# Gate projection of a bidirectional state-space stage: two 64-row matmul tiles on a tensor and its shifted copy

### Which function is being tuned?

```python
zxbcdt = x @ in_proj                                   # x: layer-normed tokens, 1024 x 64
z, xbc, dt = jnp.split(zxbcdt, [D_INNER, D_INNER + CONV_DIM], axis=-1)   # z: 1024 x 128
xp = jnp.pad(xbc, ((0, 0), (K - 1, 0), (0, 0)))
conv = sum((xp[:, i:i + l, :] * conv_w[:, i] for i in range(K))) + conv_b
xbc = jax.nn.silu(conv)
...
yg = y.reshape(b, l, D_INNER) * jax.nn.silu(z)
```

### What does the change do?

For each half h of the tokens the matmul now reads 64 rows: rows 0 to 63 of `taps` and `w_z` for the first half, rows 64 to 127 for the second, at the column where the shifted copy holds token 512. The weight is copied into both halves of `w_z`, and the memset of `w_z` goes.

```diff
                     for h in range(2):
-                        pe.matmul(take(("z", v, h))[:, :], w_z[:, d, :], src(0, h * HALF, HALF),
+                        rows, start = slice(h * C, (h + 1) * C), PAD + h * (1 + HALF)
+                        pe.matmul(take(("z", v, h))[:, :], w_z[rows, d, :], taps[rows, img, start:start + HALF],
                                   start=True, stop=True).then_inc(s_full, 1)
...
-                for t in (w_z, w_tok, taps, bias_parts):
+                for t in (w_tok, taps, bias_parts):
                     dve.memset(t[tuple(slice(None) for _ in t.shape)], 0.0).then_inc(s_set, 1)
...
-                    dve.tensor_copy(w_z[0:C, d, :], in_proj[0:C, d, 0:D_INNER]).then_inc(s_set, 1)
+                    dve.tensor_copy(w_z[:, d, :], in_proj[:, d, 0:D_INNER]).then_inc(s_set, 1)
...
-N_MEMSET = 10
+N_MEMSET = 9
```

### What does the profiler show before the change?

One profiled execution on the slowest core, in us unless ns is written; L12 is line 12 of the kernel. 1 busy time (PEld: TensorE's weight loads), 2 busy tenths in 40 slices (PEclk: granted clock), 3 DMA queues, 4 the chain that ended last, 5 costly groups with the idle time before them and its releaser, 6 DMA issues. The chain is left out here.

```text
span 2604.4 us, 50059 instructions
## 1 busy us (share of the span) xinstructions
PE 2443.6 (94%) x20488; PEld 1445.4 (55%) x20488; DVE 1672.1 (64%) x2296; ACT 1298.8 (50%) x2048; POOL 1721.3 (66%) x1003
## 2 busy tenths in 40 slices
PE   6999999999999999999999699999999999977888
PEld 3445445455455454454554377777777777753343
DVE  5766666666766666667665356766676666665666
ACT  3545555555555555554555365656665666541110
POOL 3767777777877777777778377777777777740000
PEclk9999999999999999999999799999999999998999
DMA  4000000000000000000000000000000000000000
GB/s 108 1 9 1 1 9 1 9 1 1 9 1 1 9 1 9 1 1 9 1 1 1 18 2 10 10 2 10 2 10 10 2 10 10 2 3 8 17 17 25
DMA packets 6116, 22.98 MB, mean 9 GB/s; under 512 B 1264, under 2 KB 1264, under 8 KB 5888
## 3 DMA queue, kind: packets, MB, share of 16 engines
q1 hardware_dynamic: 5600, 18.45, 2.9%
q10 hardware_dynamic: 288, 1.32, 0.2%
HBM read 11.37 MB, written 4.19 MB: 6 GB/s over the span
## 5 line engine op out<-in xcount | busy, mean ns | idle before, releaser
L436 POOL TENSOR_TENSOR sums<-sums,prob 128x1024 f32<-128x1024 f32 x384 | 922.0, 2401 | 260.3 <-ACT prob L467 229.6
L570 DVE TENSOR_REDUCE half_max<-rows 128x2 f32<-128x1024 f32 x508 | 621.9, 1224 | 360.7 <-PE rows L781 359.5
L467 ACT ACTIVATE prob<-scores 128x1024 f32<-128x1024 f32 x512 | 497.9, 1024 | 411.9 <-PE scores L805 404.6
L820 PE MATMUL o_acc<-prob,v_keys 128*64 128x512 f32 x2048 | 487.1, 597 | 0.0
L1667 POOL TENSOR_TENSOR da_mask<-consts,da_high 128x512 fp32r<-128x512 f32 x256 | 304.5, 1189 | 228.3 <-DVE da_low L1494 132.0
L1667 POOL TENSOR_TENSOR da_mask<-consts,da_low 128x512 fp32r<-128x512 f32 x256 | 295.4, 1154 | 0.0
L820 PEld LDWEIGHTS o_acc<-prob,v_keys 128*64 128x64 f32 x2048 | 142.3, 137 | 255.6 <-issue 228.5
L781 PE MATMUL rows<-k_hi,q_hi 64*128 64x512 f32 x1016 | 232.6, 454 | 20.9 <-DVE half_max L570 20.5
L781 PEld LDWEIGHTS rows<-k_hi,q_hi 64*128 64x128 f32 x1016 | 95.5, 184 | 211.6 <-issue 149.2
L436 POOL TENSOR_TENSOR sums<-prob 128x1024 f32<-128x1024 f32 x64 | 151.8, 2371 | 85.4 <-ACT prob L467 85.4
L1532 DVE TENSOR_TENSOR weights<-bank,g 128x512 f32<-128x512 f32 x256 | 159.2, 683 | 72.2 <-ACT bank L1406 69.4
(11 more groups left out here) (225 smaller groups left out, 3737.5 us busy)
## 6 DMA issues: line engine op xcount, KB each, us to landing
taps<-taps SPq DMA_DIRECT2D x16, 256.0 KB, 2.9
out_dram<-X SPq DMA_DIRECT2D x16, 256.0 KB, 3.1
X<-in_x_dram SPq DMA_DIRECT2D x6, 512.0 KB, 10.5
h_cond<-in_L_conv_q_cond_dram SPq DMA_DIRECT2D x16, 128.0 KB, 2.7
X<-in_x_dram SPq DMA_DIRECT2D x4, 256.0 KB, 4.5
h_cond<-in_L_conv_k_a_cond_dram SPq DMA_DIRECT2D x8, 128.0 KB, 2.6
h_cond<-in_L_conv_k_b_cond_dram SPq DMA_DIRECT2D x8, 128.0 KB, 2.9
mamba_weights<-in_w_mamba_dram SPq DMA_DIRECT2D x1, 977.0 KB, 16.4
```

The source lines that it names most:

```text
L436: pool.tensor_tensor(sums[:, u % 2, :, :], so_far, prob[:, t % RING, :, :], ALU.add).then_inc(s_sum, 1)
L467: act.activation(prob[:, t % RING, :, :], scores[t % 2][:, :, :], ACT.Exp, scale=float(C) ** -0.5).then_inc(s_exp, 1)
L570: dve.tensor_reduce(half_max[:, u % 2, :, i // 2, i % 2], rows_at(p, r)[:, :, :], AX_X, ALU.max).then_inc(s_rows_free, 1)
L820: mm = pe.matmul(o_acc[head_rows(x), :], v_keys[:, 1 - m, b, h * C:(h + 1) * C], prob[:, t % RING, x, :], start=(b == 0), stop=(b == STEPS ...
```

### How fast was the old version?

| | |
|---|---|
| median of 3 runs | 2601.19 us |
| lowest, highest | 2598.02, 2604.4 us |
| profiled execution: time, span | 2606.17 us, 2604.4 us |
| PE busy | 2443.6 us (94%) |
| DVE (VectorE) busy | 1672.1 us (64%) |
| ACT (ScalarE) busy | 1298.8 us (50%) |
| POOL (GpSimd) busy | 1721.3 us (66%) |
| first and last z matmul start | 1474.2 us, 2282.2 us |

### What did the forecast say?

The prediction took PE to set the pace in the second stage, with ScalarE capping the gain. It took 0.55 us a unit times 32, about 17 us, giving 2584 us, range 2573 to 2594 us.

### What happened to the run time?

Change in run time: -0.16%.

| | before | after |
|---|---|---|
| median of 20 runs each | 2601.14 us | 2596.31 us |
| lowest, highest | 2597.41, 2605.43 us | 2594.6, 2601.16 us |
| ratio, 95% interval | | 0.9984, 0.9977 to 0.9991 |
| span of the profiled execution | 2604.4 us | 2594.5 us |
| first z matmul of the first unit to that of the last | 806.7 us | 802.1 us |

The kernel became 4.8 us faster by the medians; the ratio gives 0.16%. The stretch that holds the 32 units became 4.7 us shorter, which is about the whole gain. The two profiled spans differ by more, 9.9 us, as the profiled execution of before, with 2606.17 us, was slower than any of the 20 runs.

The account below looks back on a forecast made before the run.

Parts of the forecast that it names:

- PE sets the pace: Second stage: PE is busy 459.44 of 480 us, so less work on it should shorten the stage unless another chain takes over.
- the two tiles stream at once: z's pair of 64-row tiles in each unit: both should stream together, saving 41% of 1.89 us, 0.78 us a unit.
- The saving on PE: z's matmul pair: 0.78 us a unit from overlap, of which the second bank's wait leaves 0.56 us.
- one unit stands for all 32: Second stage: the gain read from one unit, 0.55 us, was multiplied by 32 to about 17 us.
- a slower outcome: z's tiles run one after the other and PE gaps drop its clock; two stretches cost about 13 us, 2614 us; chance 0.04.
- The price of the second bank: The second tile's bank, freed by VectorE's first product, comes free 0.22 us after the first tile starts.
- ScalarE caps the gain: ScalarE's own chain bypasses these matmuls and waited only 0.58 us for the last token group, limiting the gain to 0.55 us.
- the missing memset: Set-up: one memset less was said to be worth little, with no figure given.

### Why the prediction missed

The forecast was 2584 us with a range of 2573 to 2594 us; the median is 2596.31 us. The direction was right, and the gain was 4.8 us instead of 17 us. The main cause is a cost on PE that the forecast put at nothing: the gate projection z stands between full-array matmuls, and as a pair of 64-row tiles it costs 0.39 us at its two edges, of the 0.86 us a unit that the overlap of the tiles can save. The second cause is that in every fourth unit the tiles do not overlap at all. The first three units of a group of four (two directions, two images) are called ordinary here.

**That PE sets the pace** held. With 448 of the 512 columns of each unit's second z matmul left out, z held PE for 0.69 us less a unit and the kernel took 14.9 us less; with both z matmuls on the same 64-row tile, so that nothing overlaps, it took 13.5 us more.

**That the two tiles stream at once** held where both PSUM banks are free. With z moved behind the first token group, so that in an ordinary unit they are, the four records of a pair held PE for 1.06 us, against 1.75 us on 128 rows in the same order.

**The saving on PE, 0.56 us a unit once the wait for the second bank was taken off, was the step that failed.** It was taken from the ratio of two groups of 16 records, each from its first start to its last end, and left out what happens on either side of such a group. Before, z stood between full-array matmuls and its weights loaded while the matmul ahead still streamed. As a 64-row tile it begins with a pause of 0.10 us and a load of 0.10 us that nothing hides, and the full-array matmul behind it does the same, 0.09 us and 0.10 us. The sum for an ordinary unit: 0.86 us by overlap (0.78 us was said), less 0.24 us for the second bank, less 0.39 us for the two edges, leaves 0.23 us; measured 0.22 us. The edges were shown alone: with both halves on one 64-row tile, so that the edges stay and the overlap goes, an ordinary unit lost 0.39 us and the kernel 13.5 us, 11 us of it by the sum of the edges and most of the rest at the start of the stage.

The Trainium skill, TensorEngine Tiling (Array Packing), section Tiling Modes, says under its key properties that changing the tiling mode, and not just the tile, drains TensorE. This trace agrees: the load of z's weights waits until 0.33 us after the last full-array matmul began, where it had begun 0.01 us after it. The Trainium skill, TensorE: Matmul & The Clock Gate, Part 2, says that PE's queue pulls weight loads ahead of matmuls in flight. The trace before shows that for z, and the trace after shows it gone at both edges: coming out, the token group's load began 0.52 us after the last z record, together with its own matmul, where it had begun together with that z record.

**That one unit stands for all 32** failed too. In every fourth unit ScalarE first does the layer norm of the next image pair, VectorE's products and with them the second bank come late, and the second tile starts 1.44 us after the first. Nothing overlaps, which the prediction had named only for a slower outcome, with a fall of the clock that did not come (granted 1.00 from 1500 to 1980 us), and the unit became 0.19 us longer. Of the some 13 us that stayed away, about 8 us lie in the 24 ordinary units (0.22 us instead of 0.55 us) and about 6 us in the eight others (0.19 us lost instead of 0.55 us gained); the start of the stage gave about 0.5 us more than its share.

**The price of the second bank** came out near in an ordinary unit, 0.24 us from the first tile's start to the second's where 0.22 us was said, but partly by luck. VectorE's first product, which frees the bank, was taken to last 0.62 us, the mean of four; it lasts 0.69 us, and before the change it ended 0.29 us after z's start. The unforeseen pause moved z's start 0.10 us towards that end, and the second tile began 0.05 us after it. Without the edges the wait would have been about 0.34 us and the gain about 0.52 us, an estimate from these figures; so the edges took about 0.3 us net. That the wait has a price was shown: with z behind the first token group, an ordinary unit gained 0.49 us over the same order on 128 rows, and the kernel 12.3 us.

**That ScalarE caps the gain at about 0.55 us a unit** fits the one run that came so far: with the 448 columns left out, 0.54 us arrived in an ordinary unit, and PE waited for ScalarE's reads of z. But the prediction took the cap for the gain. The change left ScalarE still waiting 0.36 us for the last token group in an ordinary unit, so the cap played no part in the result.

**That the missing memset is worth little** stands: it took 0.27 us once, in the set-up.

### What carries over to other kernels?

A pair of row tiles between full-array matmuls pays at both edges, here 0.39 us of the 0.86 us that the overlap can save: count the changes of tiling on PE first, and let as much tiled work as possible share one pair of edges (that sharing was not tried here). The pair also needs both of its banks at the same moment, so look at when the second comes free in every kind of unit, not in one. The length of a group of records, from its first start to its last end, holds little of its edges; read the gap ahead of it, its first record, and the gap and the first record behind it as well.

### What was not expected of the hardware?

The sign of a change of tiling stood already in the trace of the kernel before, at line 1244, the product of `c_chan` and `b_chan` on 32-row tiles: going in from tiles of 32 columns and coming out to a full-array matmul, and below it the shortest, median and longest record of the line in ns.

```profile
1701.39 0.23 PE L1235 MATMUL bank<-d_a,one 128*32 128x8 f32 x8
1701.55 0.38 PE L1244 MATMUL bank<-c_chan,b_chan 32*128 32x128 f32 x2
...
1702.64 0.38 PE L1288 MATMUL y_ps<-c_e,state 128*128 128x128 f32 x1
...
L1244 PE MATMUL bank<-c_chan,b_chan x512: 270/270/574, 1488.5 to 2304.6; 32*128 32x128 f32 x171
```

The first two records, which start within 0.01 us of each other, last 0.37 us each, where the median of the line is 0.27 us: 0.10 us longer, as z's first record is after the change. Coming out, the first full-array record lasts 0.38 us, and the ones behind it 0.28 us. Within a run of tiles the later records cost nothing extra: with both halves of z on one 64-row tile, the records from the second on follow each other by 0.43 us, as on the full array.
